# A Mamba block with routed experts: the loads, the first statistics and the first dt chain put in another order

**Profiler page.** How to read it: one execution, slowest core, us unless ns; L and a number is a source line. 1 busy time by engine, 2 the same in 40 slices (tenths; PEclk the granted TensorE clock), 3 DMA queues, 4 the chain that set the end, 5 groups by cost and what they waited for, 6 DMA issues and landing times.

```text
span 1059.5 us, 25213 instructions
## 1 busy us (share of the span) xinstructions
PE 736.5 (70%) x9124; PEld 638.1 (60%) x9124; DVE 944.1 (89%) x1461; ACT 638.6 (60%) x877; POOL 677.2 (64%) x289
## 2 busy tenths in 40 slices
PE   3457576776867686777776867777656730899995
PEld 1155565565656565665666656666645630899995
DVE  2499999999999999999999999999999954688885
ACT  4778586777686578757775787577634320333431
POOL 1057666765886687669766866786588343256665
PEclk9669879987888798869788887888797865899998
DMA  2400230042124113511340133114201726444542
GB/s 66 161 3 19 82 106 21 3 160 66 44 67 154 46 51 75 161 50 40 89 152 28 53 124 104 36 48 160 66 24 38 223 84 197 118 132 130 138 135 63
DMA packets 79615, 93.17 MB, mean 88 GB/s; under 512 B 8145, under 2 KB 64801, under 8 KB 79521
## 3 DMA queue, kind: packets, MB, share of 16 engines
q1 hardware_dynamic: 73120, 74.44, 23.7%
q0 software_dynamic: 6400, 17.34, 4.5%
HBM read 66.79 MB, written 20.77 MB: 83 GB/s over the span
## 4 chain that ended last, share of the span: by engine, by line
DVE 56%; issue 15%; PE 14%; ACT 4%; DMA 3%; SPq 3%; DVEq 2%; POOL 2%; POOLq 0%; ACTq 0%
DVE h L1067 42%; PE y L1356 3%; PE drive L1417 3%; PE y L1430 3%; DVE stat L889 2%; DVE late_w L900 2%; DVE e_dt L913 2%; ACT decay L658 1%; DMA h<-mod_rows_d 1%; POOL sorted_d L547 1%; DMA decay<-sorted_d 1%; PE drive L1337 1%; DVE dt L918 1%; SPq L475 1%; DVE du_parts L935 1%
## 5 line engine op out<-in xcount | busy, mean ns | idle before, releaser
L597 POOL TENSOR_TENSOR h<-h,c_rep 128x2048 f32<-128x2048 f32 x125 | 510.6, 4085 | 267.3 <-DVE h L1067 85.6
L1067 DVE TENSOR_TENSOR_SCAN h<-decay,drive 128x512 f32<-128x512 f32 x512 | 580.3, 1198 | 11.5 <-PE drive L1337 9.7
L658 ACT ACTIVATE decay<-dt,a_neg 128x1024 f32<-128x1024 bf16 x256 | 279.1, 1143 | 77.7 <-DVE h L1067 77.5
L1356 PE MATMUL y<-ident_f,h 128*128 128x128 f32 x2048 | 319.5, 323 | 1.0 <-DVE h L1073 0.5
L1356 PEld LDWEIGHTS y<-ident_f,h 128*128 128x128 f32 x2048 | 295.7, 171 | 12.8 <-issue 5.7
L1337 PE MATMUL drive<-late_w,duT 64*128 64x64 bf16 x4096 | 109.3, 201 | 194.5 <-DVE h L1067 189.4
L1337 PEld LDWEIGHTS drive<-late_w,duT 64*128 64x128 bf16 x4096 | 81.8, 101 | 237.3 <-DVE h L1067 201.0
L619 POOL DMA_INDIRECT out<-h2T,ids x72 | 88.6, 1231 | 68.8 <-DVE h2T L1167 52.1
L850 ACT ACTIVATE u<-drive 128x512 f32<-128x512 f32 x72 | 43.0, 598 | 85.7 <-PE drive L1417 80.9
L547 POOL DMA_INDIRECT sorted_d<-h,slot_i x64 | 68.3, 1067 | 38.7 <-DMA h<-mod_rows_d 16.0
L1417 PE MATMUL drive<-decay,c_rep 128*128 128x128 f32 x576 | 70.1, 282 | 0.7 <-ACT decay L841 0.7
(11 more groups left out here) (149 smaller groups left out, 822.1 us busy)
## 6 DMA issues: line engine op xcount, KB each, us to landing
c_rep<-c_rows_d SPq DMA_DIRECT2D x64, 512.0 KB, 7.2
decay<-sorted_d SPq DMA_DIRECT2D x72, 128.0 KB
decay<-sorted_d SPq DMA_DIRECT2D x72, 64.5 KB
x_sb<-x_in SPq DMA_DIRECT2D x9, 512.0 KB, 4.0
x<-x_in SPq DMA_DIRECT2D x8, 512.0 KB, 6.1
h<-x SPq DMA_DIRECT2D x8, 512.0 KB, 3.9
h<-mod_rows_d SPq DMA_DIRECT2D x16, 256.0 KB, 12.0
late_w<-w_fc_in SPq DMA_DIRECT2D x8, 256.0 KB, 5.9
```

The source lines that it names most:

```text
L597: pool.tensor_tensor(hk, hk, c_rep[:, pair, :, :], ALU.mult).then_inc(s_hc, 1)
L658: last = act.activation(decay[:, DECAY_SLOT[k], s, :], dt[:, half, :], ACT.Exp, scale=a_neg[:, half, 2 * pair + s:2 * pair + s + 1])
L1067: last = dve.tensor_tensor_scan(h[:, k % H_RING, s, t0], decay[:, DECAY_SLOT[k], s, t0], pairs[:, :, s], 0.0, ALU.mult, ALU.add)
L1356: last = pe.matmul(y[:, b, q * P:(q + 1) * P], h[:, k % H_RING, s, t0:t0 + P], ident_f[:, :], start=first and q == 0, stop=final and q == ...
```

**Old kernel.**

| what | value |
|---|---|
| time, median of 3 runs | 1057.31 us (1057.11 to 1058.0) |
| the profiled execution's own time | 1061.31 us |
| its span in the profile | 1059.5 us |
| first scan on VectorE starts | 53.96 us |
| stretch 0 to 54 us: VectorE, ScalarE, TensorE busy | 16.85, 32.34, 21.29 us |
| stretch 54 to 160 us: VectorE busy | 103.31 us |
| stretch 420 to 740 us: VectorE busy | 312.90 us |
| stretch 800 to 1060 us: TensorE, VectorE busy | 184.66, 196.15 us |
| granted TensorE clock in that stretch, share of full speed | 0.84 |

**Task.**

```python
mod = (_silu(L0_c) @ L0_wmod).reshape(L0_c.shape[0], 6, 1, -1)
sa, ca, ga, sb, cb, gb = (mod[:, 0], mod[:, 1], ...)
ga = (2 * (ga >= 0) - 1) * jnp.maximum(jnp.abs(ga), 0.25)       # gb alike
h = _layernorm(x, axis=-1) * (1 + ca) + sa
x = x + ga * attn(h)
h = _layernorm(x, axis=-1) * (1 + cb) + sb
x = x + gb * ffn(h)

def attn(x):
    x_in, z = jnp.split(x.astype(BF) @ in_proj_w.T, 2, axis=-1)
    x_conv = _silu(causal_depthwise_conv(x_in, conv_w, conv_b))
    proj = x_conv @ x_proj_w.T
    dt_raw, B_ssm, C_ssm = proj[..., :64], proj[..., 64:80], proj[..., 80:]
    delta = jax.nn.softplus(dt_raw @ dt_proj_w.T + dt_proj_b)
    A = -jnp.exp(A_log)
    # over time t, for each of 256 channels and 16 states:
    #   h = exp(delta_t * A) * h + delta_t * u_t * B_t ;  y_t = sum over states of h * C_t
    y = _ssm_scan(x_conv, delta, A, B_ssm, C_ssm)
    return ((y + x_conv * D_skip) * _silu(z)) @ out_proj_w.T
```

**Change tried.** The first load that SyncE issues is x; c and wmod count on a semaphore `s_cond` of their own, the vectors on `s_vecb`, and the seven others stay on `s_w`, for which TensorE now waits ahead of the input projection. VectorE takes the statistics of x first, then normalises the tiles of the second batch while ScalarE normalises those of the first; the diagonals, gates and modulation copies (`first_mod`) come after that. For the first half of chunk 0, Abs, Exp, Ln, the softplus, the product with u, the high and low parts, the first exponentials, and the waits of the transposes and of the first drive go batch by batch, with semaphores whose names end in `_b0`. Two of the five diagonals of B that were built ahead of the softplus are built after the low part. The later chunks are left as they were.

```diff
@@ -90,7 +90,7 @@
-FIRST_DIAG_PART = 5 * (10.5,) + (13.5,) + DIAG_PART[6:]
+FIRST_DIAG_PART = 3 * (10.5,) + 2 * (14.5,) + (15.5,) + DIAG_PART[6:]
...
@@ -377,15 +382,15 @@
         block = ctx.enter_context(nc.Block())
-        N_WEIGHTS, N_CONST, LINKS = 10, 21, 15
+        N_WEIGHTS, N_CONST, LINKS = 7, 21, 15
...
         def _(sp):
-            sp.dma_start(c_sb[:, :], cT).then_inc(s_w, 16)
-            sp.dma_start(wmod_sb, wmod).then_inc(s_w, 16)
             sp.dma_start(x_sb[:, :, :], x_v[0]).then_inc(s_x, 16)
-            sp.dma_start(vec_b[:, :, :], vecs).then_inc(s_w, 16)
+            sp.dma_start(c_sb[:, :], cT).then_inc(s_cond, 16)
+            sp.dma_start(wmod_sb, wmod).then_inc(s_cond, 16)
+            sp.dma_start(vec_b[:, :, :], vecs).then_inc(s_vecb, 16)
             sp.dma_start(w_in[:, :], w_inT).then_inc(s_w, 16)
@@ -629,22 +634,23 @@
-            act.wait_ge(s_w, 16 * N_WEIGHTS)
+            act.wait_ge(s_cond, 32)
...
-            act.wait_ge(s_vec, 1)
-            act.activation(a_neg[:, :, :], vec[:, :, TAPS + 3:], ACT.Exp).then_inc(s_aexp, 1)
...
-            act.wait_ge(s_mod, 1)
-            for n in range(2):
-                at = 2 * n * BATCH
-                act.copy(mod_cols[:, 2 * n, :], drive[:, 0, at:at + BATCH]).then_inc(s_modsb, 1)
-                act.activation(mod_cols[:, 2 * n + 1, :], drive[:, 0, at + BATCH:at + 2 * BATCH], ACT.Identity,
-                               bias=ones_f[:, 0:1]).then_inc(s_modsb, 1)
-            act.copy(mod_rows, drive[0:BATCH, 1, 0:2 * D].rearrange("p (k d) -> p k d", d=D)).then_inc(s_modsb, 1)
-            act.wait_ge(s_modsb, 5)
-            act.wait_ge(s_modrow, 1)
-            act.wait_ge(s_aneg, 1)
+            def first_mod():
+                act.wait_ge(s_mod, 1)
+                for n in range(2):
+                    at = 2 * n * BATCH
+                    act.copy(mod_cols[:, 2 * n, :], drive[:, 0, at:at + BATCH]).then_inc(s_modsb, 1)
+                    act.activation(mod_cols[:, 2 * n + 1, :], drive[:, 0, at + BATCH:at + 2 * BATCH], ACT.Identity,
+                                   bias=ones_f[:, 0:1]).then_inc(s_modsb, 1)
+                act.copy(mod_rows, drive[0:BATCH, 1, 0:2 * D].rearrange("p (k d) -> p k d", d=D)).then_inc(s_modsb, 1)
+                act.wait_ge(s_vec, 1)
+                act.activation(a_neg[:, :, :], vec[:, :, TAPS + 3:], ACT.Exp).then_inc(s_aexp, 1)
+                act.wait_ge(s_modsb, 5)
@@ -652,6 +658,15 @@
                 half, pair = divmod(k, PAIRS)
+                if known(i * STEPS + k, 1):
+                    act.wait_ge(s_aneg, 1)
+                    for b, (dt_done, done) in enumerate(((s_dt_b0, s_decay_b0), (s_dt, s_decay))):
+                        t0 = slice(b * SEQ, (b + 1) * SEQ)
+                        act.wait_ge(dt_done, 1)
+                        for s in range(2):
+                            last = act.activation(decay[:, 0, s, t0], dt[:, 0, t0], ACT.Exp, scale=a_neg[:, 0, s:s + 1])
+                        last.then_inc(done, 1)
+                    return
                 if pair == 0:
@@ -673,13 +688,26 @@
                 act.wait_ge(s_shifted, n + 1)
-                for t in range(TT):
+                for t in range(TT // 2 if src is x_sb and known(n, 1) else TT):
                     last = act.activation(dst[:, t, :], src[:, t, :], ACT.Identity, scale=r[:, t:t + 1], bias=sh[:, t:t + 1])
...
                 n = 2 * j + half
+                if known(n, 1):
+                    act.wait_ge(s_modrow, 1)
+                    for b, (soft, done) in enumerate(((s_soft_b0, s_log_b0), (s_soft, s_log))):
+                        t0 = slice(b * SEQ, (b + 1) * SEQ)
+                        act.wait_ge(s_v, b + 1)
+                        act.activation(e_dt[:, t0], v_dt[:, 0, t0], ACT.Abs).then_inc(soft, 1)
+                        act.wait_ge(soft, 1)
+                        act.activation(e_dt[:, t0], e_dt[:, t0], ACT.Exp, scale=-1.0).then_inc(soft, 1)
+                        act.wait_ge(soft, 2)
+                        act.activation(l_dt[:, t0], e_dt[:, t0], ACT.Ln, bias=ones_f[:, 0:1]).then_inc(done, 1)
+                    return
                 if not known(n, 1):
@@ -694,6 +722,12 @@
                     act.wait_ge(s_duT, 2 * n)
+                if known(n, 1):
+                    for b, (du_done, done) in enumerate(((s_du_b0, s_high_b0), (s_du, s_high))):
+                        act.wait_ge(du_done, 1)
+                        act.copy(du_parts[:, b * BLK_B:(b + 1) * BLK_B, :, 0, :], du[:, b * SEQ:(b + 1) * SEQ].rearrange(
+                            "p (k q t) -> p k q t", q=2, t=BLK)).then_inc(done, 1)
+                    return
                 act.wait_ge(s_du, n + 1)
@@ -803,6 +837,8 @@
                 prepare_part(0, part, Banks(0, 0, 0, 0, [PREPARE]))
+                if part == 2.5:
+                    first_mod()
                 if part == 8:
@@ -861,29 +897,32 @@
-            dve.wait_ge(s_w, 16 * N_WEIGHTS)
-            dve.tensor_copy(vec[:, :, :], vec_b[:, :, :]).then_inc(s_vec, 1)
-            dve.wait_ge(s_vec, 1)
-            dve.wait_ge(s_const, N_CONST)
...
-            dve.scalar_tensor_tensor(mod_out, gate_sign, -1.0, gate_abs, ALU.add, ALU.mult
-                                     ).then_inc(s_modrow, 1)
+            def first_mod():
+                dve.wait_ge(s_vecb, 16)
+                dve.tensor_copy(vec[:, :, :], vec_b[:, :, :]).then_inc(s_vec, 1)
+                dve.wait_ge(s_vec, 1)
+                dve.wait_ge(s_const, N_CONST)
...
+                    dve.tensor_scalar(d_diag[:, half, :], ident_b[:, :], vec[:, half, TAPS + 2:TAPS + 3], None, ALU.mult
+                                      ).then_inc(s_convd, 1)
+                dve.wait_ge(s_aexp, 1)
+                dve.tensor_scalar(a_neg[:, :, :], a_neg[:, :, :], -1.0, None, ALU.mult).then_inc(s_aneg, 1)
...
+                dve.wait_ge(s_rows, 3)
+                dve.scalar_tensor_tensor(mod_out, gate_sign, -1.0, gate_abs, ALU.add, ALU.mult
+                                         ).then_inc(s_modrow, 1)
@@ -906,9 +945,29 @@
+            def product_of(j, half, b):
+                t0 = slice(b * SEQ, (b + 1) * SEQ)
+                return dve.tensor_tensor(du[:, t0].rearrange("p (n q t) -> p q n t", n=BLK_B, q=2),
+                                         dt[:, half, t0].rearrange("p (q n t) -> p q n t", q=2, n=BLK_B),
+                                         u[:, parity(j), half, t0].rearrange("p (q n t) -> p q n t", q=2, n=BLK_B),
+                                         ALU.mult)
             def softplus(j, half):
...
                 n = 2 * j + half + 1
+                if known(n, 2):
+                    for b, (log, log1p, done) in enumerate(((s_log_b0, s_log1p_b0, s_dt_b0), (s_log, s_log1p, s_dt))):
+                        t0 = slice(b * SEQ, (b + 1) * SEQ)
+                        dve.wait_ge(log, 1)
+                        dve.scalar_tensor_tensor(e_dt[:, t0], l_dt[:, t0], LN_SERIES, e_dt[:, t0], ALU.max, ALU.min
+                                                 ).then_inc(log1p, 1)
+                        dve.wait_ge(log1p, 1)
+                        dve.scalar_tensor_tensor(dt[:, 0, t0], v_dt[:, 0, t0], 0.0, e_dt[:, t0], ALU.max, ALU.add
+                                                 ).then_inc(done, 1)
+                        dve.wait_ge(done, 1)
+                        product_of(0, 0, b).then_inc(s_du if b else s_du_b0, 1)
+                    return
                 dve.wait_ge(s_log, n)
@@ -920,17 +979,21 @@
+                if known(2 * j + half, 1):
+                    return
                 dve.wait_ge(s_dt, 2 * j + half + 1)
-                for b in range(CH_B):
-                    t0 = slice(b * SEQ, (b + 1) * SEQ)
-                    last = dve.tensor_tensor(du[:, t0].rearrange("p (n q t) -> p q n t", n=BLK_B, q=2),
-                                             dt[:, half, t0].rearrange("p (q n t) -> p q n t", q=2, n=BLK_B),
-                                             u[:, parity(j), half, t0].rearrange("p (q n t) -> p q n t", q=2, n=BLK_B),
-                                             ALU.mult)
-                last.then_inc(s_du, 1)
+                product_of(j, half, 0)
+                product_of(j, half, 1).then_inc(s_du, 1)
...
+                if known(2 * j + half, 1):
+                    for b, (high, done) in enumerate(((s_high_b0, s_low_b0), (s_high, s_low))):
+                        blocks = slice(b * BLK_B, (b + 1) * BLK_B)
+                        dve.wait_ge(high, 1)
+                        dve.tensor_tensor(du_parts[:, blocks, :, 1, :], du[:, b * SEQ:(b + 1) * SEQ].rearrange(
+                            "p (k q t) -> p k q t", q=2, t=BLK), du_parts[:, blocks, :, 0, :], ALU.subtract).then_inc(done, 1)
+                    return
                 dve.wait_ge(s_high, 2 * j + half + 1)
@@ -999,9 +1062,15 @@
-            for j in range(2):
-                for part in PARTS:
-                    early_part(j, part)
```

(57 more changed lines are left out.)

**Forecast.** The prediction took VectorE to bound the kernel from 54 us on; 9.5 us from the start and about 3 from the dt chain sum to 12.5, 1057.3 to 1044.8. It forecast 1045.0 us, range 1041.0 to 1050.0.

**Outcome.** Faster: a run takes 1.1% less time than it did.

The changed kernel takes 1046.93 us (median of 4, 1045.77 to 1048.69) against 1057.65 us before (median of 4, 1057.11 to 1059.43). The ratio is 0.9894, 95% interval 0.988 to 0.9908, so 9.7 to 12.7 us are saved. The profiled execution took 1047.26 us, its span is 1045.5 us. The first scan starts at 40.80 us and not at 53.96: 13.16 us sooner.

What follows compares the result with a forecast made beforehand.

Steps and rivals of the forecast that it cites:

- VectorE bounds the kernel after the first scan: From 54 us on, VectorE's scans and helpers fill 255.68 of 260 us, so an earlier first scan moves everything behind it.
- the new order of the start: Before the first scan: earlier statistics 8.1 us, shared normalisation 1.6, modulation copies -0.2; together 9.5 us.
- the dt chain by batch: From the end of v_dt to the first scan: 14.83 us shrink to 11.6, about 3 us less.
- The statistics came 8.87 us sooner: Start of the kernel: statistics of x start near 5.7 instead of 13.80, 8.1 us sooner, with x landing after 4.9 us.
- the halved normalisation: Before the transposes: ScalarE normalises 4 tiles instead of 8, VectorE the others beside it, another 1.6 us.
- The fear that the table load of ScalarE might come too late: Beside the first statistics: silu and the 1.3 us table load just about keep up; a later wmod may lose some.
- The modulation copies: Behind the normalisation on ScalarE: about 1 us, mostly hidden under the first transposes, -0.2 us.
- Half an instruction: In the chain from v_dt to the first scan: six ScalarE steps by batch of about 0.6 us each, 3.6 together.
- ScalarE's order limits this part: Before the first scan: ScalarE works in order, and both batches' steps stand before the first copy of duT.
- no more was to be had: In the chain from v_dt to the first scan: not more than about 3 us can be saved.
- The second softplus: Some gain may be lost before it, as its slack shrinks from about 2.4 to 1 us.
- A clock lower through the last 260 us: Granted clock falls from 0.84 to about 0.79, costing about 14 us and ending near 1060; slower was given 0.03.

**Why the prediction was right.**

**The main cause: the first chunk's statistics no longer stand behind work that only later steps need.** They start at 4.93 us instead of 13.80. With the diagonals, modulation copies and gates put back ahead of them, x still loaded first and the semaphores still separate, they started at 11.62, the first scan came 6.80 us later, and the kernel was 6.3 us slower than the changed one (ratio 0.9954 against 0.9894, each to the kernel before). With x put back to third in the queue of loads its statistics started 1.62 us later. With all tiles normalised on ScalarE the first transposes came 1.58 us later. At the start of the convolution the whole change stands 10.20 us ahead (24.98 to 14.78); undone one at a time these three cost 6.51, 1.47 and 1.58 there.

Such costs needn't add up, and the separate semaphores were never undone alone. An estimate of what they are worth: in the changed kernel w_router, the last load, is issued at 6.64 and lands 1.7 us later, at about 8.3, while silu starts at 6.03 on c and wmod. With one semaphore for all loads silu, and the first `rstd` behind it, would come about 2.3 us later.

**That VectorE bounds the kernel after the first scan, so that what is won ahead of it is kept, was right, but the time gained less than the lead.** The first scan comes 13.16 us sooner (53.96 to 40.80) and the time falls by 10.7 us (interval 9.7 to 12.7). With the new order of the start alone the first scan came 10.40 us sooner and the time fell by 0.97% (0.9903, 0.9883 to 0.9923); with the dt chain by batch alone 3.04 us sooner, 0.77 of it in code that wasn't changed, and no measurable difference (0.9997, 0.9983 to 1.001). In all seven kernels compared with the one before, the time saved by the ratio is below the lead at the first scan, by 0.1 to 3.2 us.

Where the rest goes is open. In the profile of the changed kernel 1.1 us are gone by the end of the last scan: in one stretch of 61 us VectorE waited 0.7 us for a `drive` while TensorE ran at a granted clock of 0.83, where the kernel before had 0.94 and no such wait, and the lead fell from 13.37 to 12.12. But the stage behind the scans took 212.4 us and not 214.3, so the two profiled executions differ by 14.0 us in all. The missing 2.4 us (13.16 to 10.7) thus can't be placed by these two profiles. Runs of one kernel differ by nearly as much (1057.11 to 1059.43 before), but the interval of the gain ends at 12.7, below the lead.

**The forecast of 9.5 us for the new order of the start was too small.** It measured 10.20 at the start of the convolution and, with the new order alone, 10.40 at the first scan. The statistics came 8.87 us sooner and not 8.1: the forecast had x landing after 4.9 us, as when c and wmod are ahead of it; issued first, it took 4.1. From the statistics to the first transposes 1.41 us were won (6.52 to 5.11), where 1.6 were forecast for the halved normalisation. The fear that the table load of ScalarE might come too late was right in kind, at 0.24 us (moments ready at 7.32, `rstd` at 7.56). The modulation copies were priced at 0.2 us; from the transposes to the convolution the changed kernel takes 0.08 more (4.74, 4.66 before).

**The term that was mis-sized: the dt chain by batch, forecast to shrink from 14.83 us to 11.6.** From Abs to the first scan it took 12.96 us, 1.87 less and not 3, the same in each kernel with the batch-wise chain in this order; with the new order of the start alone it took 14.83, as before. (The chain is Abs, Exp, Ln, softplus, the product with u, its high and low parts, the transposes, the copy of duT and the first `drive`.) The second product was forecast 5.7 us after the start of Abs and ended at 6.27, the exponentials 8.6 and 9.38, the copy of duT 10.9 and 12.10, so the chain was late by 0.6 from its halves, and by as much again behind the exponentials. Half an instruction was priced at about 0.6 us. On ScalarE a step of 1,024 columns takes 1.07 us (Abs, Exp) or 1.15 (Ln) and one of 512 takes 0.64 or 0.73; on VectorE 1.24 and 0.70. So a split costs 0.16 us on VectorE and 0.21 to 0.30 on ScalarE, and the four exponentials take 2.56 us instead of 2.18 for two. What was won is 0.9 us up to the second product (7.17 to 6.27 us), 0.44 at the high part and 0.91 because the first `drive` waits for one copy of duT and not for two, less 0.38 at the exponentials.

The batch-wise waits may win a little ahead of that: from the copy of the projection to Abs it took 3.57 and 3.93 us in the two kernels without them and 3.17 to 3.43 in those with them. No run separates this from the pace of TensorE.

The Trainium skill, page "VectorE: DVE Perf Modes", section "The TRN2 errata — SBUF-src ops pay a fixed extra latency per instruction", has for ScalarE a fixed 224 cycles and one per element at 1.2 GHz; an estimate by it is 0.61 us for 512 columns and 1.04 for 1,024. The traces' 0.63 and 1.06 (Abs and Exp) agree within 0.02; Ln lies 0.11 above it, at 0.72 and 1.15.

**That ScalarE's order limits this part was right; that no more was to be had was not.** The forecast took the place of the exponentials ahead of the copy of duT as given. With them moved behind the copies, Abs to the first scan fell from 12.96 to 11.83 us. Whether the whole time gains by it isn't shown (ratio 0.9866 against 0.9894, with overlapping intervals).

**The range held, and the sum at the first scan came near for partly opposite reasons, which is luck.** 9.5 + 3 = 12.5 was forecast there, 13.16 came: 10.20 up to the convolution, 1.87 from Abs on, and 1.1 in between, where the 16 matmuls of the convolution took 5.24 us and not 5.94. That pace changes from one execution to the next whatever is changed (5.24 and 4.67 in two kernels with the same code up to there). The time fell by 10.7, 1.6 less than the forecast's 12.3 (1057.3 to 1045.0).

**The other two fears didn't come true.** The second softplus was to have less slack: from the first scan to the low part behind it there are 26.45 us in both kernels, so nothing is lost there. A clock lower through the last 260 us was to cost about 14 us; it is 0.84 in both kernels. The price was too high besides: 184.66 us of TensorE's work at 0.79 instead of 0.84 are 11.7 us more.

**Whether the dt chain's 1.9 us arrive at the end is open.** The kernel with that part alone doesn't show them in its time, and its profile loses 1.08 of 3.04 us by the end of the last scan. Between the two low parts named above it took 61.33 us, much as the changed kernel (61.39), where the kernel before took 60.14. The dt chain by batch isn't enough to bring this about, as three other kernels with it took 60.14 to 60.15 there; that it has no part in it isn't shown, as no kernel without it was that slow there.

**What to carry to other kernels.**

Before the bounding engine has its first work, an engine's order of instructions is a chain of its own: list what the first result needs, and put all else behind it, even small things. 3.3 us of diagonals and gates, with a wait of 2.1 in their midst and one of 1.3 ahead of them, cost 6.8 us here. One semaphore for all loads can make the last small one the first one's price (here by an estimate of 2.3 us, not by a run); give what is needed first its own, and issue it first. Splitting a chain to overlap two engines pays only for what it takes off the path: price the halves by measured halves, and look at what the in-order engine does between the halves and the goal.

**What was not expected of the hardware.**

The pace of the convolution's 16 matmuls of 128x512 differed between executions with the same code up to there: 5.94 us in the kernel before and 5.16 with only the later dt chain altered; 5.24 in the changed kernel and 4.67 with only the later exponentials moved. The medians of the single matmuls were 630, 387, 436 and 378 ns; the shortest (376 to 378) and the longest (631 to 634) are alike in all four, only their number differs. In the slow part the group's weight loads start 0.43 us apart (25.38, 25.81 and 26.23 in the kernel before); in the kernel with x third in the queue, where all 16 are fast, eight matmuls take 1.89 us together, which is 0.22 apart. So the slow ones run at half the pace. The granted clock is 1.00 throughout these stretches, the 2.4 GHz level, so the clock row doesn't show what made the first ones slow; TensorE had been busy for 1.68 of 2 us and 2.38 of 3 us ahead of them in the kernel before. The Trainium skill, page "TensorE: Matmul & The Clock Gate", section "What's actually happening", says that an idle engine gets 1.2 GHz and a busy one 2.4 GHz, and that the moment of the step varies from run to run. The two kinds of matmul inside one group fit that, the granted clock in the row beside them doesn't. What a first stage costs on TensorE is therefore uncertain by about 0.8 us in a single profile.
